# Graph attention on eight cores: adjacency units 2 to 29 loaded two at a time, from rows of 16 KB

## The chip, the cores and the metric

The kernel runs on all 8 cores of one Trainium2 chip. Each core works on its own slice, and no core waits for another inside the kernel. The metric is the device time of the slowest core in microseconds (us). An engine here is one of TensorE (PE, with its weight loads PEld), VectorE (DVE), ScalarE (ACT), GpSimd (POOL) and SyncE (SP). A transfer is carried out by 16 DMA engines of the core, whichever queue issued it.

## The reference

One graph attention layer with 4 heads, a residual and a layer norm, over N = 8192 nodes with 128 features; `adj` is a dense 8192 x 8192 float32 matrix of zeros and ones.

```python
h_prime = (x @ weight.T).reshape(n, heads, f_out)
alpha_src = jnp.sum(h_prime * att_src, axis=-1)
alpha_dst = jnp.sum(h_prime * att_dst, axis=-1)
C = alpha_src[None, :, :] + alpha_dst[:, None, :]
adj_t = adj_matrix.T[..., None]
tau = adj_t * jnp.exp(jnp.maximum(0.2 * C, C))
tau_sum = jnp.sum(tau, axis=1, keepdims=True)
att_weights = tau / tau_sum
z = jnp.einsum('mnh,nhf->mhf', adj_t * att_weights, h_prime)
out = layernorm(x + z.reshape(n, heads * f_out) + bias)
```

## The kernel before

Each core owns 1024 target nodes (8 blocks of 128) and needs the 8192 x 1024 slice of the adjacency that belongs to them, 32 MB of float32 in DRAM. The slice is cut into 32 **units** of 2 tiles of 128 source nodes (`UNITS` = 32, `UT` = 2), so one unit is 128 partitions x 2 x 1024 values: 8 KB of float32 for a partition in DRAM, 2 KB as fp8 in the core's memory. POOL's queue loads each unit with one `dma_start` that casts float32 to fp8 on the way (`load(u)`, L837 and L838); each load has a semaphore of its own, `a_loaded[u]`. Units 0 to 15 go to `adj_low`, units 16 to 31 to `adj_high`, which is the memory of `x_all` (the features, dead once h has been computed); the trace names the latter `x_all<-in_adj`. Units 0 and 1 are issued once x load 6 of 10 has landed (`X_BEFORE_ADJ`), units 2 to 15 once the last x load has landed, units 16 to 31 once PE and DVE have finished with `x_all`.

The work runs in two passes of 2 heads each over the 32 units, 64 steps k in all. For step k, three engines work in turn. DVE (L522, `compare`) and ACT (L392, `sign`) write a mask of 128 x 2 x 1024 for each of the two heads into one of `NMASK` = 9 buffers: which branch of the maximum holds. DVE then packs it with the adjacency unit (L533, `pack_unit(k)`): a shift and an AND on 32-bit words, 128 x 1024. In pass one `pack_unit` first waits for `a_loaded[k]`. PE (L354 and L358, `products`) multiplies the unit and its two masks with the prepared values of the source nodes, 48 matmuls for a unit. DVE also makes those values, for 4 units at once (L628 `low_parts`, L639 `product`, at k = 3, 7, 11, ...). In DVE's program step k is: the compares of unit k + 2 (`LEAD`), then, where due, `low_parts` and `product`, then `pack_unit(k)`; all of this order is fixed by hand. Pass two uses the same adjacency from memory. At its start ACT copies the sums of pass one out (L444 `evacuate`), and DVE finishes pass one between the steps k = 36 to 43 (`end_first_pass`).

SP loads the own rows of x for the residual (`x_res`, L261, 1024 rows of 512 B) behind unit 4 (`RES_BEHIND` = 4: it waits for `a_loaded[4]`). DVE adds the bias to it at step k = 26 (`BIAS_AT`, L707). In pass two POOL's queue also casts the values of later parts (`vals<-fbuf`, L861).

Of the kernel before, what the change touches and what calls it, by code (L numbers as in the profile page):

```python
# [14 lines left out]
P = 128  # L15
UT = 2


def gat_residual_layernorm(nc, xT, x_own, adj, weights, att_cols, bias, out):
# [8 lines left out]
    UNITS = TILES // UT  # L28
# [46 lines left out]
    ADJ_FIRST = 2  # L75
    X_BEFORE_ADJ = 6
    RES_BEHIND = 4
    ADJ_HALF = UNITS // 2
    WEIGHTS_AT = 10
    BIAS_AT = 26  # L80
    SUMS_AT = 1
# [20 lines left out]
    with ctx:  # L102
        def sb(name, shape, dt):
            return ctx.enter_context(nc.sbuf_tensor(name, shape, dt))

        def sem(name):
            return ctx.enter_context(nc.semaphore(name))


        x_all = sb("x_all", [P, N], F32)  # L110
        adj_low = sb("adj_low", [P, ADJ_HALF, UT, OWN], F8)
        adj_high = x_all[:, :].bitcast(F8).rearrange("p (u j m) -> p u j m", u=UNITS - ADJ_HALF, j=UT)

        def adj_unit(u):
            return adj_low[:, u, :, :] if u < ADJ_HALF else adj_high[:, u - ADJ_HALF, :, :]

# [55 lines left out]
        bias_loaded = sem("bias_loaded")  # L172
        res_loaded = sem("res_loaded")
        x_loaded = [sem(f"x_loaded{i}") for i in range(len(XLOADS))]
        a_loaded = [sem(f"a_loaded{i}") for i in range(UNITS)]
        out_stored = sem("out_stored")

        pool_const = sem("pool_const")
# [70 lines left out]
        def factors(n, t0, t1):  # L249
            return fbuf[:, n % NF, t0 * HP:t1 * HP, :, :].rearrange("p (t h) k v -> p t (h k v)", t=t1 - t0)  # L250
# [3 lines left out]
        @block.sync  # L254
        def _(sp):
            sp.dma_start(att_in[:, :], att_cols).then_inc(att_loaded, 16)
            for i in range(len(XLOADS)):
                sp.dma_start(x_all[:, starts[i]:starts[i + 1]], xT[:, starts[i]:starts[i + 1]]).then_inc(x_loaded[i], 16)  # L258
            sp.dma_start(bias_bc[:, :], bias.partition_broadcast(P)).then_inc(bias_loaded, 16)
            sp.wait_ge(a_loaded[RES_BEHIND], 16)  # L260
            sp.dma_start(x_res[:, :, :], x_own.rearrange("(b p) f -> p b f", p=P)).then_inc(res_loaded, 16)  # L261
            out_t = out.rearrange("(b p) f -> p b f", p=P)
            scaled = 0
            for e, (b0, nb) in enumerate(GROUPS):
                if e < SCALAR_NORMS:
                    scaled += nb
                    sp.wait_ge(y_scaled, scaled)
                else:
                    sp.wait_ge(y_ready, e - SCALAR_NORMS + 1)
                sp.dma_start(out_t[:, b0:b0 + nb, :], y[:, b0:b0 + nb, :]).then_inc(out_stored, 16)  # L270
            sp.wait_ge(out_stored, 16 * len(GROUPS))
# [111 lines left out]
        def _(act):  # L383
# [44 lines left out]
            def high_parts(n):  # L428
                if n >= NV:
                    act.wait_ge(units_done, PART_UNIT[n - NV + 1])  # L430
                act.wait_ge(f_ready, n)
                tiles = PART_TILES[n]
                nc.scalar.copy(vals[:, n % NV, 0, 0:tiles, :], factors(n, 0, tiles)).then_inc(hi_ready, 1)  # L433
# [20 lines left out]
            for k in range(EARLY_SIGNED, TOTAL):  # L454
# [5 lines left out]
                elif k + 3 in PART_UNIT[3:CAST_FROM]:  # L460
                    high_parts(PART_OF[k + 3])
                if k == WEIGHTS_AT + 1:
                    act.wait_ge(weights_shifted, 1)
# [22 lines left out]
        def _(dve):  # L486
# [38 lines left out]

            def pack_unit(k):
                if k < UNITS:
                    dve.wait_ge(a_loaded[k], 16)
                dve.wait_ge(compared, k + 1)
                dve.wait_ge(signs_ready, k + 1)  # L530
                flags = mask_words[:, k % NMASK, :, :]
                adj_words = adj_unit(k % UNITS).rearrange("p j m -> p (j m)").bitcast(I32)
                nc.vector.scalar_tensor_tensor(flags, flags, SIGN_SHIFT,  # L533
                                               adj_words.unsqueeze(1).to_broadcast([P, HP, UT * OWN // 4]),
                                               ALU.logical_shift_right, ALU.bitwise_and).then_inc(masks_ready, 1)
# [6 lines left out]
            for c in range(CHUNKS):  # L542
# [28 lines left out]
                if c == FIRST_PACK:  # L571
                    pack_unit(0)
# [69 lines left out]
            def compare_unit(k):  # L642
                if k >= TOTAL:
                    return
                if k >= NMASK:
                    dve.wait_ge(units_done, k - NMASK + 1)
                if k == UNITS:
                    dve.wait_ge(dbc_scalar, 5)
                    dve.wait_ge(dbc_vector, 3)
                compare(k, vector_pairs(k)).then_inc(compared, 1)  # L650
# [41 lines left out]
            product(1)  # L692
            dve.wait_ge(negated, 2)
            pack_unit(1)
            low_parts(1)
            product(2)

            for k in range(2, TOTAL):
                compare_unit(k + LEAD)
                if k == WEIGHTS_AT:  # L700
                    dve.wait_ge(dcol_copied, BLKS // CH)
# [7 lines left out]
                if k + 1 in PART_UNIT[2:PARTS]:  # L709
                    n = PART_OF[k + 1]  # L710
# [107 lines left out]
        @block.gpsimd  # L818
        def _(pool):
            nc.gpsimd.memset(ident[:, :], 0.0)  # L820
            nc.gpsimd.memset(head_of[:, :], 1.0).then_inc(pool_const, 1)
            pool.wait_ge(pool_const, 1)
            nc.gpsimd.affine_select(out=ident[:, :], in_=ident[:, :], compare_op=ALU.not_equal, fill=1.0, base=0,
                                    pattern=[[-1, P]], channel_multiplier=1)

            nc.gpsimd.affine_select(out=head_of[:, :], in_=head_of[:, :], compare_op=ALU.is_ge, fill=0.0, base=0,
                                    pattern=[[-FO, HEADS]], channel_multiplier=1).then_inc(pool_const, 1)
            pool.wait_ge(pool_const, 2)
            nc.gpsimd.affine_select(out=head_of[:, :], in_=head_of[:, :], compare_op=ALU.is_ge, fill=0.0, base=FO - 1,
                                    pattern=[[FO, HEADS]], channel_multiplier=-1).then_inc(consts_ready, 1)  # L830

            nc.gpsimd.tensor_copy(mx_scale[:, :], ident[0:MAXIMA, 0:MAXIMA]).then_inc(pool_const, 1)
            pool.wait_ge(pool_const, 3)
            nc.gpsimd.tensor_scalar(mx_scale[:, HEADS:HEADS + 1], mx_scale[:, HEADS:HEADS + 1], 1.0 / TOP, None, ALU.mult).then_inc(scale_ready, 1)
            nc.gpsimd.memset(halfpow[:, :], -0.5).then_inc(half_ready, 1)

            def load(u):  # L837
                pool.dma_start(adj_unit(u), adj[u]).then_inc(a_loaded[u], 16)  # L838

            pool.wait_ge(x_loaded[X_BEFORE_ADJ], 16)  # L840
            for u in range(ADJ_FIRST):
                load(u)
            pool.wait_ge(x_loaded[len(XLOADS) - 1], 16)
            for u in range(ADJ_FIRST, ADJ_HALF):
                load(u)
            pool.wait_ge(s_copied, CHUNKS)
            nc.gpsimd.memset(hq[:, :, FO], 1.0).then_inc(ones_set, 1)


            pool.wait_ge(reduced, len(XLOADS))  # L850
            pool.wait_ge(h_ready, CHUNKS)
            pool.wait_ge(dbc_ready, 2 * HEADS)
            for u in range(ADJ_HALF, UNITS):
                load(u)


            for n in range(CAST_FROM, PARTS):
                pool.wait_ge(f_ready, n)
                pool.wait_ge(units_done, PART_UNIT[n - NV + 1])
                tiles = PART_TILES[n]  # L860
                pool.dma_start(vals[:, n % NV, 0, 0:tiles, :], factors(n, 0, tiles)).then_inc(hi_cast, 16)  # L861

            pool.wait_ge(half_ready, 1)
            for e, (b0, nb) in enumerate(GROUPS):
                pool.wait_ge(var_ready, e + 1)
                nc.gpsimd.tensor_tensor(rstd[:, b0:b0 + nb], rstd[:, b0:b0 + nb], halfpow[:, b0:b0 + nb], ALU.pow).then_inc(rstd_ready, 1)
# [36 lines left out]
```

## Time and profile before

| what | us |
|---|---|
| median of 3 runs | 237.72 (236.36 to 239.14) |
| the profiled execution's own time | 239.62 |
| its span, slowest core (core 0), first to last instruction | 237.9 |
| spans of the 8 cores | 237.9, 236.4, 236.5, 236.5, 236.5, 234.5, 237.0, 236.9 |
| granted TensorE clock, mean of each core | 0.977 to 0.988 |

The profiled execution took 1.7 us more than its span, and 1.9 us more than the median of the runs. All positions in time below are counted from the start of the span of core 0. Rows that name a transfer by KB give the size at its destination; for the adjacency the source is four times that.

### The profile page before, as it was taken

Reading aid. Unit: us, or ns where it says so; the run is one execution under the profiler, and the core shown is the slowest. Engines: PE = TensorE matmul, PEld = TensorE weight load, DVE = VectorE, ACT = ScalarE, POOL = GpSimd, SP = SyncE. Lnnn points to the kernel's source line nnn. Section 1 sums busy time; section 2 is a strip of 40 time slices with the busy share of each in tenths; the row PEclk is TensorE's granted clock in tenths of the full one; section 3 lists DMA queues with packets and bytes.
Section 4 is the critical chain, followed back from the end, with each engine's and each line's share of the span. In section 5 each row is a group of like instructions: output and inputs, shape, how many; then the busy total and the mean of one; then the engine's idle time right before and its main releaser. Section 6 shows DMA issues by size and latency. Waiting matters only on the chain.

```text
span 237.9 us, 7378 instructions; the slowest of 8 cores (234.5 to 237.9 us)
## 1 busy us (share of the span) xinstructions
PE 213.1 (90%) x3301; PEld 204.2 (86%) x3301; DVE 213.0 (90%) x321; ACT 195.9 (82%) x220; POOL 27.6 (12%) x55
## 2 busy tenths in 40 slices
PE   7998988799999898989889799979899999999930
PEld 7787657699998798979889799979899999999930
DVE  2479989999987989797989999999999999998693
ACT  2359967799999899979697599999999999992240
POOL 2018729300000000000000000000000000000011
PEclk9999999999999999999999999999999999999995
DMA  5998999999999999999992202020202020200002
GB/s 114 274 322 72 79 79 79 90 92 105 93 98 84 87 86 83 87 85 87 84 76 22 48 3 47 3 48 3 45 3 50 4 45 8 43 3 3 0 25 66
DMA packets 9632, 16.20 MB, mean 68 GB/s; under 512 B 1024, under 2 KB 3328, under 8 KB 9600
## 3 DMA queue, kind: packets, MB, share of 16 engines
q0 software_dynamic: 5616, 10.28, 48.4%
q1 hardware_dynamic: 3840, 5.31, 8.6%
q8 instruction: 26, 0.43, 0.8%
q10 hardware_dynamic: 144, 0.13, 0.2%
q14 instruction: 6, 0.05, 0.1%
HBM read 38.47 MB, written 0.52 MB: 164 GB/s over the span
## 4 chain that ended last, share of the span: by engine, by line
DVE 33%; DMA 25%; PE 21%; issue 10%; POOL 4%; SPq 3%; another core or an unknown queue 2%; POOLq 0%; DVEq 0%; ACT 0%
DMA adj_low<-in_adj 21%; PE ps L358 14%; DVE mask L522 11%; DVE mask L533 10%; PE ps L354 7%; DMA x_all<-in_xT 5%; POOL adj_low L838 3%; DVE vals L628 3%; DVE fbuf L639 3%; SPq L258 3%; DVE hp L660 1%; DVE hp L737 1%; DVE stats L686 0%; POOLq L102 0%
## 5 line engine op out<-in xcount | busy, mean ns | idle before, releaser
L358 PE MATMUL ps<-vals,mask 128*128 128x132 f16 x2048 | 180.9, 219 | 0.0
L392 ACT ACTIVATE mask<-d_bc,s_all 128x1024 fp8e4<-128x1024 f32 x158 | 166.7, 1152 | 0.0
L358 PEld LDWEIGHTS ps<-vals,mask 128*128 128x128 fp8e4 x2048 | 159.0, 96 | 0.0
L354 PE MATMUL ps<-vals,adj_low 128*128 128x132 f16 x512 | 90.1, 221 | 6.1 <-DVE mask L533 5.9
L354 PE MATMUL ps<-vals,x_all 128*128 128x132 f16 x512 | 90.0, 221 | 5.4 <-DVE mask L533 5.4
L522 DVE TENSOR_SCALAR mask<-d_bc,neg_s 128x1024 fp8e4<-128x1024 f32 x98 | 70.8, 749 | 0.0
L354 PEld LDWEIGHTS ps<-vals,adj_low 128*128 128x128 fp8e4 x512 | 49.1, 96 | 7.6 <-DVE mask L533 4.6
L354 PEld LDWEIGHTS ps<-vals,x_all 128*128 128x128 fp8e4 x512 | 49.2, 96 | 6.5 <-DVE mask L533 6.4
L533 DVE SCALAR_TENSOR_TENSOR mask<-mask,x_all 128x1024 int32<-128x1024 int32 x32 | 39.0, 1224 | 5.2 <-DMA x_all<-in_adj 5.0
L533 DVE SCALAR_TENSOR_TENSOR mask<-mask,adj_low 128x1024 int32<-128x1024 int32 x32 | 39.0, 1220 | 2.4 <-DMA adj_low<-in_adj 2.4
L861 POOL DMA_DIRECT2D vals<-fbuf x7 | 3.7, 527 | 154.4 <-DVE fbuf L639 142.3
L304 PEld LDWEIGHTS ps<-w_rhs,x_all 128*128 128x128 f32 x128 | 17.2, 208 | 3.1 <-issue 2.0
L639 DVE TENSOR_TENSOR fbuf<-hp,e 128x1056 f32<-128x1056 f32 (+1 forms) x16 | 19.5, 1219 | 0.0
L628 DVE TENSOR_TENSOR vals<-fbuf,vals 128x1056 f16<-128x1056 f32 (+1 forms) x16 | 19.5, 1220 | 0.0
L304 PE MATMUL ps<-w_rhs,x_all 128*128 128x132 f32 (+1 forms) x128 | 18.5, 302 | 1.1 <-ACT hp L407 1.1
L433 ACT CAST vals<-fbuf 128x1056 f16<-128x1056 f32 (+1 forms) x9 | 9.2, 1020 | 7.6 <-DVE fbuf L639 5.7
L545 DVE TENSOR_REDUCE x_top<-x_all 128x1 f32<-128x1024 f32 (+1 forms) x10 | 10.0, 1004 | 3.3 <-DMA x_all<-in_xT 3.3
L838 POOL DMA_DIRECT2D adj_low<-in_adj x16 | 10.5, 670 | 15.3 <-DMA x_all<-in_xT 15.3
L407 ACT COPY hp<-ps 128x528 f32<-128x528 f32 x16 | 9.4, 624 | 2.6 <-PE ps L304 2.6
L481 ACT COPY hp<-ps 128x198 f32<-128x198 f32 x8 | 2.6, 323 | 10.2 <-PE ps L338 10.2
L838 POOL DMA_DIRECT2D x_all<-in_adj x16 | 8.9, 590 | 3.5 <-PE ps L291 3.5
L291 PE MATMUL ps<-x_all,w_rhs 128*128 128x512 f32 x16 | 8.2, 624 | 0.0
(87 smaller groups left out, 73.2 us busy)
## 6 DMA issues: line engine op xcount, KB each, us to landing
adj_low<-in_adj POOLq DMA_DIRECT2D x16, 256.0 KB, 29.9
x_all<-in_adj POOLq DMA_DIRECT2D x16, 256.0 KB, 67.7
x_all<-in_xT SPq DMA_DIRECT2D x6, 512.0 KB, 10.9
vals<-fbuf POOLq DMA_DIRECT2D x7, 264.0 KB, 2.9
x_all<-in_xT SPq DMA_DIRECT2D x4, 256.0 KB, 8.6
x_res<-in_x_own SPq DMA_DIRECT2D x1, 512.0 KB, 34.5
out<-y SPq DMA_DIRECT2D x2, 192.0 KB, 2.0
w_in<-in_weights ACTq DMA_DIRECT2D x1, 128.0 KB, 2.9
```

Of the source, the lines that this page charges most:

```text
L304: last = nc.tensor.matmul(ps[:, HBANK + (2 * c + j // 2) % HBANKS, j % 2 * HSTEP:j % 2 * HSTEP + cols], x_all[:, t * P:(t + 1) * P], w_rhs ...
L354: nc.tensor.matmul(ps[:, b, HP * 2 * PW:SETS * 2 * PW].rearrange("p (l h v) -> p l h v", l=2, h=HP), adj_unit(u)[:, j, m], v.rearrange("p ...
L358: last = nc.tensor.matmul(ps[:, b, h * 2 * PW:(h + 1) * 2 * PW].rearrange("p (l w) -> p l w", l=2), mask8[:, k % NMASK, h, j, m], v[:, :, ...
L392: return nc.scalar.activation(mask8[:, k % NMASK, h, j, :], d_bc[:, i * HP + h, :], ACT.Sign, bias=s_all[:, at:at + 1], saturate=False)
L407: nc.scalar.copy(hp[:, :, c * CH * RW:(c + 1) * CH * RW].rearrange("p s (t w) -> p t s w", t=CH), tiles[:, :, 0:ROW].rearrange("p t (s w) ...
L433: nc.scalar.copy(vals[:, n % NV, 0, 0:tiles, :], factors(n, 0, tiles)).then_inc(hi_ready, 1)
L522: last = nc.vector.tensor_scalar(mask8[:, k % NMASK, h, j, :], d_bc[:, i * HP + h, :], neg_s[:, at:at + 1], 0.5, ALU.is_gt, ALU.subtract, ...
L533: nc.vector.scalar_tensor_tensor(flags, flags, SIGN_SHIFT, adj_words.unsqueeze(1).to_broadcast([P, HP, UT * OWN // 4]), ALU.logical_shift_ ...
L545: nc.vector.tensor_reduce(x_top[:, loads:loads + 1], x_all[:, starts[loads]:starts[loads + 1]], axis=AX.X, op=ALU.max, apply_absolute_valu ...
L628: nc.vector.tensor_tensor(vals[:, n % NV, 1, 0:tiles, :], factors(n, 0, tiles), vals[:, n % NV, 0, 0:tiles, :], ALU.subtract).then_inc(lo_ ...
L639: nc.vector.tensor_tensor(fbuf[:, n % NF, 0:shape[1], :, :], hq[:, q, :].unsqueeze(2).to_broadcast(shape), e12[:, q, :].unsqueeze(3).to_br ...
L838: pool.dma_start(adj_unit(u), adj[u]).then_inc(a_loaded[u], 16)
```

## The change

Units 2 to 29 are loaded in 14 pairs; units 0, 1, 30 and 31 are still loaded alone, so there are 18 loads in place of 32. The host lays the adjacency out so that the two units of a pair (2m, 2m + 1) stand side by side in each partition's row: 16 KB in one run for a pair load, 4 KB at the destination; a load of one unit takes half of such a row, 8 KB out of each 16 KB. The semaphores are now one for each load, and `pack_unit(k)` and the wait ahead of `x_res` look up the load that holds their unit (`ADJ_LOAD_OF`). The order and the conditions of the issues stay. The split between the two halves of memory falls at load 9 (unit 16).

```diff
+    ADJ_LOADS = [1, 1] + [2] * ((UNITS - 4) // 2) + [1, 1]
+    ADJ_START = [sum(ADJ_LOADS[:n]) for n in range(len(ADJ_LOADS) + 1)]
+    ADJ_LOAD_OF = [n for n, units in enumerate(ADJ_LOADS) for _ in range(units)]
...
-        a_loaded = [sem(f"a_loaded{i}") for i in range(UNITS)]
+        a_loaded = [sem(f"a_loaded{i}") for i in range(len(ADJ_LOADS))]
...
-            sp.wait_ge(a_loaded[RES_BEHIND], 16)
+            sp.wait_ge(a_loaded[ADJ_LOAD_OF[RES_BEHIND]], 16)
...
-                    dve.wait_ge(a_loaded[k], 16)
+                    dve.wait_ge(a_loaded[ADJ_LOAD_OF[k]], 16)
...
-            def load(u):
-                pool.dma_start(adj_unit(u), adj[u]).then_inc(a_loaded[u], 16)
+            def load(n):
+                u, units = ADJ_START[n], ADJ_LOADS[n]
+                half = adj_low[:, u:u + units, :, :] if u < ADJ_HALF else adj_high[:, u - ADJ_HALF:u - ADJ_HALF + units, :, :]
+                pool.dma_start(half, adj[u // 2, :, u % 2:u % 2 + units, :, :]).then_inc(a_loaded[n], 16)
 
             pool.wait_ge(x_loaded[X_BEFORE_ADJ], 16)
-            for u in range(ADJ_FIRST):
-                load(u)
+            for n in range(ADJ_FIRST):
+                load(n)
             pool.wait_ge(x_loaded[len(XLOADS) - 1], 16)
-            for u in range(ADJ_FIRST, ADJ_HALF):
-                load(u)
+            for n in range(ADJ_FIRST, ADJ_LOAD_OF[ADJ_HALF]):
+                load(n)
...
-            for u in range(ADJ_HALF, UNITS):
-                load(u)
+            for n in range(ADJ_LOAD_OF[ADJ_HALF], len(ADJ_LOADS)):
+                load(n)
...
-        a = adj[order, mine].reshape(n // (UT * P), UT, P, own).transpose(0, 2, 1, 3)
+        a = adj[order, mine].reshape(n // (2 * UT * P), 2, UT, P, own).transpose(0, 3, 1, 2, 4)
```

## Rows read from the trace of the kernel before

**Rows 1.** The page, part 1: busy us, share of the span, instructions.

```profile
PE 213.1 (90%) x3301; PEld 204.2 (86%) x3301; DVE 213.0 (90%) x321; ACT 195.9 (82%) x220; POOL 27.6 (12%) x55
```

**Rows 2.** Busy time in stretches: stretch and length, then each engine, clock, DMA.

```profile
core 0: us, PE busy (x) PEld busy (x) DVE busy (x) ACT busy (x) POOL busy (x), PEclk, DMA share, GB/s
45.00:130.00 85.00, 78.66 (x1330) 77.01 (x1328) 77.45 (x87) 79.31 (x77) 0.00 (x0) 1.00 0.98 85
130.00:172.00 42.00, 38.56 (x666) 37.89 (x663) 42.00 (x56) 38.62 (x43) 2.11 (x4) 1.00 0.15 28
...
172.00:228.00 56.00, 55.95 (x968) 55.83 (x966) 52.97 (x75) 45.83 (x49) 2.31 (x4) 1.00 0.09 17
```

**Rows 3.** Waits of the whole span: total us, times, longest us.

```profile
PE ps L354 <- DVE mask L533: 11.3, 13, 1.5
...
DVE mask L533 <- DMA x_all<-in_adj: 5.0, 7, 1.4
ACT hp L444 <- PE ps L338: 4.1, 1, 4.1
...
DVE mask L533 <- DMA adj_low<-in_adj: 2.4, 3, 1.4
```

**Rows 4.** DVE's instructions around units 26 to 31, in order of time.

```profile
113.41 1.22 DVE L707 TENSOR_TENSOR x_res<-x_res,bias_bc 128x1024 f32<-128x1024 f32 x1
114.55 1.22 DVE L533 SCALAR_TENSOR_TENSOR mask<-mask,x_all 128x1024 int32<-128x1024 int32 x1
...
118.68 1.22 DVE L533 SCALAR_TENSOR_TENSOR mask<-mask,x_all 128x1024 int32<-128x1024 int32 x1
...
121.15 1.22 DVE L533 SCALAR_TENSOR_TENSOR mask<-mask,x_all 128x1024 int32<-128x1024 int32 x1
...
123.69 1.23 DVE L533 SCALAR_TENSOR_TENSOR mask<-mask,x_all 128x1024 int32<-128x1024 int32 x1 [0.67 <-DMA x_all<-in_adj]
...
126.73 1.23 DVE L533 SCALAR_TENSOR_TENSOR mask<-mask,x_all 128x1024 int32<-128x1024 int32 x1 [0.48 <-DMA x_all<-in_adj]
...
131.53 1.22 DVE L533 SCALAR_TENSOR_TENSOR mask<-mask,x_all 128x1024 int32<-128x1024 int32 x1
```

**Rows 5.** Line 838, issues of units 0 and 1, then of units 26 and 27.

```profile
L838 POOL DMA_DIRECT2D adj_low<-in_adj x2: 543/860/1178, 16.9 to 18.1; - x2
...
DMA to landing us min/median/max: 8.1/9.5/10.9
...
L838 POOL DMA_DIRECT2D x_all<-in_adj x2: 667/696/725, 39.8 to 40.5; - x2
DMA to landing us min/median/max: 74.5/75.8/77.0
```

**Rows 6.** DMA queue lines of four stretches: 7:17, 100:120, 124.5:128.5 and 131:220 us.

```profile
q1 hardware_dynamic: 852, 3.00, 99.9%
...
q0 software_dynamic: 900, 1.63, 102.6%
...
q0 software_dynamic: 83, 0.14, 35.4%
...
q0 software_dynamic: 1008, 1.89, 11.4%
```

**Rows 7.** The page, DMA: bytes from DRAM; issues of x_res and `vals<-fbuf`.

```profile
HBM read 38.47 MB, written 0.52 MB: 164 GB/s over the span
...
vals<-fbuf POOLq DMA_DIRECT2D x7, 264.0 KB, 2.9
...
x_res<-in_x_own SPq DMA_DIRECT2D x1, 512.0 KB, 34.5
```

**Rows 8.** SP's issues and ACT's instructions, in order of time.

```profile
39.67 0.38 SPq L261 DMA_DIRECT2D x_res<-in_x_own  x1
...
46.23 10.50 ACT L392 ACTIVATE mask<-d_bc,s_all 128x1024 fp8e4<-128x1024 f32 x10
56.63 1.06 ACT L433 CAST vals<-fbuf 128x1056 f16<-128x1056 f32 x1
```

## The prediction

> **What bounds the kernel now.** I read the busy shares first [rows 1]: PE and DVE are both at 90%, ACT at 82%, so no single engine explains the time and the stretches have to be told apart. The stretches [rows 2] show three regimes. From 45 to 130 us (pass one) nobody is full: PE 78.7, DVE 77.5 and ACT 79.3 of 85 us, while the DMA engines are at 0.98. From 130 to 172 us DVE is busy for 42.00 of 42 us. From 172 to 228 us PE is busy for 55.95 of 56 us. The waits [rows 3] name the link in the first stretch: `pack_unit` (L533) waited for adjacency loads 10 times, 5.0 + 2.4 = 7.4 us, and PE in turn waited 11.3 us in 13 pieces for L533. So pass one from unit 12 on runs at the pace at which units land, and what DVE loses there is handed on whole: behind it DVE has no idle time in which to catch up until 172 us, and PE then runs full to its end. A microsecond won or lost at the last pack of pass one (131.5 us [rows 4]) is a microsecond of the result. The pace itself: unit 1, issued at 18.1, landed 10.9 later at 29.0; unit 27, issued at 40.5, landed at 117.5 [rows 5]. That is 26 units in 88.5 us, 3.40 us for 1 MB of float32.
>
> **What the change doesn't touch.** The bytes are the same: 32 x 1,048,576 B, 33.6 of the 38.47 MB that the core reads [rows 7]. POOL issues 18 loads in place of 32; unit 27 was issued 77 us before it landed [rows 5], so the queue is always many loads deep and fewer issues are worth nothing. The four single loads keep rows of 8 KB in pieces 16 KB apart.
>
> **Term 1, two units land together.** A pack of an even unit now waits for its odd neighbour too. Take the pair 26 and 27 at the old rate. Its landing is that of unit 27, 117.5. Pack 26 ran at 114.55 and pack 31 at 131.53 [rows 4]; between them lie waits of 0.67 and 0.48, so 16.98 - 1.15 = 15.8 us of DVE's own work. Pack 31 would run at 117.5 + 15.8 = 133.3, that is 1.8 us late. The same sum from the pair 28 and 29 (landed at 123.67, just ahead of pack 29 at 123.69; pack 28 ran at 121.15; 131.53 - 121.15 - 1.15 = 9.2) gives 132.9, 1.4 us late, so 26 and 27 decide: **+1.8 us**. It is not 3.4 us (one whole unit) because DVE takes less than 3.4 us for a unit and has the odd one at hand without a wait. Behind DVE's wait stand its next compares and, at every fourth step, `low_parts` and `product`; PE waits for the pack, as it does now. ACT's masks run ahead of it: 10 mask instructions and a cast, four units' share, take 10.5 + 1.06 us less a small overlap [rows 8], under 2.9 us a unit.
>
> **Term 2, the transfer of a row.** Four stretches of the DMA queues [rows 6] give the price of a row; 16 engines' time in a stretch is 16 times its length, and packets of 4 B at 0.02 us each are taken off. From 100 to 120 us: 1.026 x 320 = 328 us for 800 rows (and 100 small packets), **408 ns** for a row of 8 KB at the source. In the tail, 124.5 to 128.5: 0.354 x 64 = 22.7 us for 69 rows (and 14 small), 324 ns: the same row when the load on memory has thinned out. From 131 to 220: 0.114 x 1424 = 162 us for 896 rows of `vals<-fbuf` (and 112 small), 179 ns for a row of 4.2 KB float32 that is cast too, though its source is the core's own memory. The last two give 145 ns for 3,968 more bytes, 299 ns for 8,192 B, and so about 25 ns that a row costs whatever its length. Of 408 ns, then, 25 are per row, 299 per byte, and 84 are stall, of which the trace doesn't say whether it goes by rows or by bytes. A row of 16 KB against two of 8 KB (816 ns):
> - stall by bytes: 25 ns saved, 3%.
> - a straight line through the rates under full load: 7 to 17 us moved 3.00 MB of x in rows of 4 KB, 300 GB/s, or 218 ns a row and engine; 100 to 120 moved 1.63 x 4 MB from DRAM, 326 GB/s, 402 ns a row. 8 KB more cost another 368, so 16 KB cost 770 in place of 804: 4.2%.
> - stall by rows: 25 + 84 = 109 ns, 13%.
> - nothing, if it is not the engine's time for a row that limits but what memory gives: 0%.
>
> I take 3.6%, the middle of the first two, since they rest on rows nearest to this transfer. It applies to the 88.5 us up to the landing of the pair 26 and 27: 88.5 x 0.036 = 3.2 us earlier. **Sum: +1.8 - 3.2 = -1.4 us.** In general the result moves by 1.8 - 88.5 r, r being the share by which the time of a unit's transfer falls; it is nothing at r = 2.0%.
>
> The cover ends at DVE: without any wait for a load it gains 7.4 us and no more, which r = 10% reaches. PE could follow: it did 968 matmuls in the 56 us in which it was full [rows 2], so the 48 of a unit take 2.8 us; ACT, too, is under 2.9 against the 3.4 of now. Its wait at `evacuate` (4.1 us [rows 3]) is for PE's end of pass one, which moves with the rest.
>
> **Term 3, x_res.** Its 64 packets for each engine took 34.5 us [rows 7], 0.54 us each, since each waits its turn behind an adjacency row. It now starts when unit 5 has landed, about one unit (3.4 us) later than 39.67 [rows 8], and each packet stands behind a row that takes up to 0.4 us longer: 43.1 + 64 x 0.94 = 103. It is wanted at 113.4 [rows 4], less the gain. Nothing on the path; if a packet cost over 1.1 us, DVE would wait at L707.
>
> **Two rules weighed.** The units land 3.40 us apart while many of them are queued [rows 5]. The Trainium skill ("DMA: Bandwidth & Descriptors", Anatomy of one DMA) gives a DMA of this queue a constant 2.0 us beside its bytes; taken a load at a time that would make 4.4 us for a unit and 6.8 for a pair, an estimate of a quarter saved. The trace speaks against it here: 3.40 is already less than 4.4, so such a constant lies under its neighbours. The source rate is 326 GB/s for this core while the seven others read as well [rows 6]. The Trainium skill ("HBM Reference", Specifications) gives two cores that share a memory domain about 358 GB/s each when both stream; by that the rate could rise by 9% at most, and if 326 is what that share yields in practice, r is 0. That is rival A below; the trace is for it in that the stall vanishes when the load thins out.
>
> **Rivals.**
> - *A, memory sets the rate; two units at once cost their wait.* r near 0, also the outcome if the hardware still cuts a row of 16 KB in two. For it: 84 ns of stall in each row under full load, none in the tail. Against it: rows of 8 KB reach 326 GB/s, rows of 4 KB 300, so length has counted so far, even if the x rows also lie 32 KB apart. It gives +1.8 (up to +2.1 where another pair decides): 239.5, slower than before. It decides wherever r is under 2.0%.
> - *B, the stall goes by rows.* r of 5 to 13%: -2.6 to -7.4, 230.3 to 235.1; at 7% it is -4.4, 233.3. For it: the row of 4 KB bore a stall too. Against it: memory answers by the byte, not by the row.
> - *C, long rows load the memory worse*, r of -1 to -3%, for instance because the rows that are read at one moment lie twice as far apart: +2.7 to +4.5, 240.4 to 242.2. No row speaks for it; only that the pattern isn't in the trace.
>
> **How the numbers follow.** The profiled execution took 239.62, 1.7 over its span; the moves are taken off the median of the runs, 237.72, since they concern the inside of the span. The forecast: 237.7 - 1.4 = 236.3 (r between 2 and 4.7%, 235.3 to 237.7), chance 0.40. A 0.28, B 0.22, C 0.10. The range leaves out C's greater part and the lower half of B: 231.8 to 240.2. About 1%, 2.4 us, is what a measurement of this kernel can tell from no change: faster than that needs r over 4.7%, B and a little of the forecast's edge, 0.27; slower needs r under -0.7%, C and some of A, 0.14; within it 0.59.
>
> **What would show it.** Packets of the adjacency: 14 x 128 of 4 KB and 4 x 128 of 2 KB at the destination in place of 4,096; if there are still 4,096, A holds. Their time under full load: 780 to 790 ns for the forecast, 816 and more for A, 700 to 760 for B. The landing of unit 27: 114.3 for the forecast, 117.5 for A. DVE's waits for loads: fewer (5 to 7) and longer (1 to 3 us), all ahead of even units, about 6 us in total for the forecast, 9 for A, under 3 for B. Pack 31 at 130.1 for the forecast. Pass two unchanged: DVE full, then PE full. x_res lands near 100 us. The prediction is wrong if the time moves while the landing of unit 27 doesn't, if DVE's waits vanish and another engine (ACT at its masks) takes them over, or if the loads' pace differs between the halves.

## The result: 0.7% slower, and what the profile after shows

| | before | after |
|---|---|---|
| median of the runs, us | 237.68 (20 runs, 236.36 to 239.14) | 239.25 (20 runs, 238.28 to 240.47) |
| ratio after / before | | 1.0074, 95% interval 1.0058 to 1.0090 |
| the profiled execution's own time, its span | 239.62, 237.9 | 239.32, 237.3 |

1.6 us slower, within what I had called no change and inside the range, but on the other side of the forecast (-1.4). The two profiled executions hide it, since the one of before took 1.9 us more than its median; a second profile of the same kernel stands below (first experiment), and that is the one to compare with. Some executions of a kernel fall into a slower state, 3 to 7% longer with some cores at a clock of 0.85 to 0.89: the ratios leave them out, the medians include them.

The page of after, parts 3 and 6 (queue: packets, MB, share of 16 engines; issues: count, KB at the destination, us to landing):

```profile
q0 software_dynamic: 3600, 10.28, 47.1%
...
adj_low<-in_adj POOLq DMA_DIRECT2D x7, 512.0 KB, 34.5
x_all<-in_adj POOLq DMA_DIRECT2D x7, 512.0 KB, 68.3
...
adj_low<-in_adj POOLq DMA_DIRECT2D x2, 256.0 KB, 9.6
x_all<-in_adj POOLq DMA_DIRECT2D x2, 256.0 KB, 88.7
x_res<-in_x_own SPq DMA_DIRECT2D x1, 512.0 KB, 55.0
```

The 14 pair loads are there, and so are their long rows: 1,792 rows of 4 KB and 512 of 2 KB, 16 small packets for each of 25 loads and 896 rows of `vals` make 3,600 (5,616 before). So the change does what it says. The waits, answering to [rows 3]:

```profile
PE ps L358 <- DVE mask L537: 11.7, 12, 1.7
...
DVE mask L537 <- DMA adj_low<-in_adj: 6.0, 3, 3.2
...
DVE mask L537 <- DMA x_all<-in_adj: 3.1, 3, 2.0
```

Six waits for loads in place of ten, up to 3.2 us each in place of 1.4, all ahead of even units. The total on this core, 9.1 us, is what rival A foretold (9), but the total doesn't settle it: the mean over the eight cores is 7.4 us, between A and the forecast (6). The waits of the second profile of before are 7.5 us on its slowest core and 5.5 us on the mean, so the change added about 1.9. DVE around unit 26, and the landing of its pair (issued at 35.4, landed 79.7 later), answering to [rows 4, 5]:

```profile
115.06 1.23 DVE L537 SCALAR_TENSOR_TENSOR mask<-mask,x_all 128x1024 int32<-128x1024 int32 x1 [0.36 <-DMA x_all<-in_adj]
...
119.20 1.22 DVE L537 SCALAR_TENSOR_TENSOR mask<-mask,x_all 128x1024 int32<-128x1024 int32 x1
...
130.72 1.21 DVE L537 SCALAR_TENSOR_TENSOR mask<-mask,x_all 128x1024 int32<-128x1024 int32 x1
```

```profile
DMA to landing us min/median/max: 73.8/76.8/79.7
```

Pack 26 starts the moment its pair has landed, and pack 31 follows 130.72 - 115.06 = 15.7 us later; the working of term 1 had 15.8.

### The profile page after: what moved, and what is told of

The parts are those of the page before. It is cut to its first block, busy times and chain, and to the rows that moved or that the text cites. A ratio compares the mean times of both kernels' runs of the same rounds, so it can differ in the third digit from the quotient of the medians.

```text
span 237.3 us, 7364 instructions; the slowest of 8 cores (234.3 to 237.3 us)
## 1 busy us (share of the span) xinstructions
PE 212.2 (89%) x3301; PEld 204.2 (86%) x3301; DVE 212.4 (90%) x321; ACT 196.3 (83%) x220; POOL 19.0 (8%) x41
## 4 chain that ended last, share of the span: by engine, by line
DVE 29%; PE 26%; DMA 25%; issue 7%; ACT 5%; SPq 3%; another core or an unknown queue 2%; POOL 2%; POOLq 0%; DVEq 0%; ACTq 0%
DMA adj_low<-in_adj 20%; PE ps L362 17%; DVE mask L537 10%; PE ps L358 9%; DVE mask L526 8%; DMA x_all<-in_xT 5%; ACT mask L396 4%; DVE vals L632 3%; DVE fbuf L643 3%; SPq L262 2%; POOL adj_low L845 1%; DVE hp L664 1%; DVE hp L741 1%; ACT vals L437 1%
## 5 line engine op out<-in xcount | busy, mean ns | idle before, releaser
L537 DVE SCALAR_TENSOR_TENSOR mask<-mask,x_all 128x1024 int32<-128x1024 int32 x32 | 38.8, 1219 | 3.1 <-DMA x_all<-in_adj 3.1
L845 POOL DMA_DIRECT2D adj_low<-in_adj x9 | 6.1, 686 | 14.8 <-DMA x_all<-in_xT 14.8
L281 PEld LDWEIGHTS ps<-zeros 128*128 128x128 f16 x48 | 4.6, 138 | 1.6 <-DVE zeros L498 1.1
## 6 DMA issues: line engine op xcount, KB each, us to landing
adj_low<-in_adj POOLq DMA_DIRECT2D x7, 512.0 KB, 34.5
```

Source lines behind the costliest of these rows:

```text
L537: nc.vector.scalar_tensor_tensor(flags, flags, SIGN_SHIFT, adj_words.unsqueeze(1).to_broadcast([P, HP, UT * OWN // 4]), ALU.logical_shift_ ...
L845: pool.dma_start(half, adj[u // 2, :, u % 2:u % 2 + units, :, :]).then_inc(a_loaded[n], 16)
```

## The experiments

The first four kernels ran on one chip, on which before took 237.5 us, the others on three more, on which it took 239.2 to 239.8. Each ratio is against before on the same chip, with its 95% interval in brackets. Means over eight cores are worked out from the same rows on each core; each comes from one profiled execution. How far such means scatter shows in kernels whose units are all loaded alone in rows of 8 KB: on the first chip unit 27 lands at 113.7 in one and at 114.4 in the other.

**The kernel before once more.** No edit.

> The kernel before, once more, for the spans and granted clocks of its cores over many runs. Theory (units landing together cost DVE 1.8 us and the rate of transfer rises by only 1.8%, so the rest must lie in how the eight cores spread): ratio 1.000, slowest core about 236.0 us, and a mean clock like that of the changed kernel in its runs (0.977) at least in part of them. Rival (the changed kernel is slowed by its clock of 0.81 around 15 to 25 us, where before had 1.0): every run here has a clock of 0.987 or more.

237.36 us, ratio 0.9992 (0.9971 to 1.0012). In its profile the slowest core (core 1) has a span of 235.8 and a mean clock of 0.974, so the lower clock of after (0.972 to 0.979) isn't the change's doing, and costs nothing that shows. Its eight clocks (0.971 to 0.981) are like those of after, while the first profile of before had 0.977 to 0.988; so this profile is the one to hold against after. Its waits for loads, its DVE rows and the landing of unit 27 (issued at 38.8, landed 77.3 later, 116.0):

```profile
DVE mask L533 <- DMA x_all<-in_adj: 6.2, 6, 1.7
...
DVE mask L533 <- DMA adj_low<-in_adj: 1.3, 2, 1.1
```

```profile
113.78 1.23 DVE L533 SCALAR_TENSOR_TENSOR mask<-mask,x_all 128x1024 int32<-128x1024 int32 x1 [1.52 <-DMA x_all<-in_adj]
...
117.92 1.22 DVE L533 SCALAR_TENSOR_TENSOR mask<-mask,x_all 128x1024 int32<-128x1024 int32 x1
...
129.44 1.22 DVE L533 SCALAR_TENSOR_TENSOR mask<-mask,x_all 128x1024 int32<-128x1024 int32 x1
```

```profile
DMA to landing us min/median/max: 75.7/76.5/77.3
```

The mean over the eight cores: unit 27 lands at 113.7 here and at 113.8 in the changed kernel; pack 31 starts at 127.8 here and 129.6 there. **The landing didn't move, and the last pack of pass one is 1.8 us late**: term 1 is left and next to nothing stands against it. The forecast wanted the landing 3.2 us earlier. That r is exactly 0 isn't shown: unit 1 landed at 27.2 here and at 27.9 there, so the 26 units behind it took 86.5 and 85.9 us, 0.7% less. From 42 to 112 us, a stretch that holds nearly the whole of x_res in both, POOL's queue moved 5.69 MB here and 5.72 there (0.5% more; 5.66 and 5.68 in the next two kernels), as means over the cores. So r is about 0.5 to 1%, not 3.6%. From 98 to 112 us, with x_res landed in both, it was 1.15 against 1.19 MB, 3% more. So it isn't excluded that x_res, which in the changed kernel loads until 96 us, ate part of a larger gain; the pairs without x_res beside them weren't tried.

**The new layout, units loaded alone.**

```diff
-    ADJ_LOADS = [1, 1] + [2] * ((UNITS - 4) // 2) + [1, 1]
+    ADJ_LOADS = [1] * UNITS
```

> The new layout in DRAM, but all 32 units loaded alone, rows of 8 KB in steps of 16 KB. Theory (joint landing is the price): nothing waits for a neighbour and rows cost what they did, 408 ns; ratio 0.998 to 1.002. Rival (the layout itself loads the memory worse): ratio about 1.007 as in the changed kernel, rows over 408 ns.

237.65 us, ratio 1.0005 (0.9983 to 1.0027). Rows 16 KB apart cost nothing that shows.

**Pairs, with rows of 8 KB.**

```diff
-                pool.dma_start(half, adj[u // 2, :, u % 2:u % 2 + units, :, :])...
+                pool.dma_start(half, adj[u:u + units, :, :, :].rearrange("n p j m -> p n j m"))...
...
-        a = adj[order, mine].reshape(n // (2 * UT * P), 2, UT, P, own).transpose(0, 3, 1, 2, 4)
+        a = adj[order, mine].reshape(n // (UT * P), UT, P, own).transpose(0, 2, 1, 3)
```

> The layout of before, but units 2 to 29 loaded in pairs, each partition's part in two pieces of 8 KB: joint landing alone, with no longer rows. Theory: the full 1.8 us of joint landing and none of the rate, ratio 1.007 to 1.009, slower than or equal to the changed kernel. Rival (the price lies in the long rows or the layout): ratio 1.000 to 1.003.

239.77 us, ratio 1.0090 (1.0059 to 1.0121), 2.1 us. Landing together alone makes the whole of the change's loss. Against this kernel the changed one is 0.16% faster, 0.4 us, which is what the long rows are worth; the two intervals overlap, so it may be nothing, and by their widths it is hardly more than 0.5%, 1.2 us, where 3.2 were forecast.

**Rows of 4 KB.**

```diff
-                pool.dma_start(adj_unit(u), adj[u]).then_inc(a_loaded[u], 16)
+                pool.dma_start(adj_unit(u), adj[u].rearrange("j p m -> p j m")).then_inc(a_loaded[u], 16)
...
-        a = adj[order, mine].reshape(n // (UT * P), UT, P, own).transpose(0, 2, 1, 3)
+        a = adj[order, mine].reshape(n // (UT * P), UT, P, own)
```

> The other direction: 32 loads as before, each unit laid out by tile so that each partition's part is two pieces of 4 KB. If the rate follows the length of a row along the straight line of the prediction (218 ns for 4 KB), a unit takes 437 in place of 402 ns a row pair, 8.7%, and the result is +7.7 us, ratio 1.032; if only the 25 ns a row count, 6%, +5.4 us, 1.023. If memory sets the rate whatever the row: within 1 us, ratio 1.000 to 1.004.

239.46 us, ratio 1.0085 (1.0056 to 1.0114): 2.0 us, neither the 7.7 of the straight line, nor the 5.4 of the 25 ns alone, nor nothing. Unit 27 lands at 115.8 as the mean over the cores, 2.1 us behind the control: the length of a row does count here, by 2.2% of the way from unit 1. POOL's queue from 76 to 118 us, first the control, then after, then this kernel:

```profile
q0 software_dynamic: 1919, 3.50, 102.8%
```

```profile
q0 software_dynamic: 1013, 3.46, 97.6%
q1 hardware_dynamic: 382, 0.19, 2.4%
```

```profile
q0 software_dynamic: 3541, 3.41, 106.8%
```

Rows of 4 KB move 2.6% less than the control and take 106.8% of the engines' time in place of 102.8. The 97.6% of after stand beside 2.4% for x_res (q1), which still loads there, so they aren't idle time won. A share over 100% can only come from packets of one engine that overlap, so part of what a row costs by itself may pass while its neighbour moves; how much, this view doesn't say.

**Groups of four.** The kernel with pairs of 8 KB rows, and `ADJ_LOADS = [1, 1, 2] + [4] * 6 + [2, 1, 1]`.

> Layout and rows of 8 KB as before, but units 4 to 27 loaded four at a time (2, 3 and 28, 29 in pairs, 0, 1, 30, 31 alone). Theory (the last group of units that lands together sets the end, everything behind it runs at DVE's own pace): the sum made for the pair 26 and 27, made for the group 24 to 27 on the control's eight cores, gives +7.2 us, ratio 1.030. Rival (the price is one of many small waits, proportional to the loads that are joined: 14 pairs cost 2.1 us, 6 groups of four and two pairs some 2 to 4): ratio 1.008 to 1.017.

247.92 us, ratio 1.0361 (1.0334 to 1.0388). 8.6 us: the mechanism holds, the size was 1.4 us short. Packs 24 and 31 on the slowest core:

```profile
118.92 1.23 DVE L537 SCALAR_TENSOR_TENSOR mask<-mask,x_all 128x1024 int32<-128x1024 int32 x1 [1.79 <-DMA x_all<-in_adj]
...
139.98 1.22 DVE L537 SCALAR_TENSOR_TENSOR mask<-mask,x_all 128x1024 int32<-128x1024 int32 x1
```

Pack 24 starts at the landing of its group and pack 31 follows 21.1 us later; the same stretch in before is 131.53 - 107.82 less 2.39 of waits, 21.3. But the group itself lands late, 117.2 as the mean over the cores where unit 27 landed at 115.9 in the next but one kernel on the same chip. Why is open.

**Pairs only for units 2 to 15**, `[1, 1] + [2] * 7 + [1] * 16`, rows of 8 KB.

> Rows of 8 KB as before; units 2 to 15 in 7 pairs, units 16 to 31 alone. Theory: DVE waits more at units 10, 12 and 14, but gives it back by waiting less behind them, because it then still runs at the pace of the loads: 0.0 us, ratio 1.000. Rival (each joined landing costs its part): 7 of 14 pairs, half of 2.1 us, ratio 1.0045.

240.00 us, ratio 1.0025 (1.0006 to 1.0045). Between the two: clear of the 1.000 expected, and the rival's 1.0045 is the very edge of the interval. 0.6 us of the early waits isn't given back. Unit 27 landed at 116.4 here and at 115.9 in the next kernel, which is of that size but within the scatter of single profiles, so the cause stays open.

**One pair, 26 and 27**, `[1] * 26 + [2] + [1] * 4`.

> Rows of 8 KB as before; all units alone but 26 and 27, which are one pair. Theory: that pair is the last that decides, so it costs nearly all: +1.7 us, ratio 1.007. Rival (each joined landing costs its part): a fourteenth of 2.1 us, ratio 1.001.

241.09 us, ratio 1.0069 (1.0041 to 1.0097): a single joined pair near the end costs 1.7 us, as expected, and the interval excludes the rival's 1.001, that each joined landing costs an equal part. Pack 26 and pack 31 on its slowest core:

```profile
117.78 1.23 DVE L537 SCALAR_TENSOR_TENSOR mask<-mask,x_all 128x1024 int32<-128x1024 int32 x1 [3.36 <-DMA x_all<-in_adj]
...
133.44 1.22 DVE L537 SCALAR_TENSOR_TENSOR mask<-mask,x_all 128x1024 int32<-128x1024 int32 x1
```

15.7 us again. Behind one wait of 3.36 us DVE doesn't wait again, so it wins back what it would have waited later, and no more.

**Rates from DRAM, nothing else running.**

> Loads alone: no reference computed, the output is zeros. Each core casts 24 MB of its float32 slice to fp8 through POOL's queue in each of four stages, one behind the other, in rows of 4, 8, 16 and 32 KB (loads of 1, 1, 2 and 4 MB), then 4 MB through 8 partitions only, in rows of 16 KB. Theory (memory shared with other cores sets the rate): 319 to 330 GB/s in the stages of 8, 16 and 32 KB alike, some 2% less at 4 KB, row times in proportion to the bytes, and close to the bare 624 ns in the last stage, where half of the DMA engines ask for half of the bytes. Rival (each engine pays for each row): 326, 340 and 350 GB/s for 8, 16 and 32 KB, and rows of over 750 ns in the last stage, too. If the compute engines take part in what limits, all four rates lie above 330.

POOL's queue over 50 us of each of the first four stages (rows of 4, 8, 16, 32 KB), slowest core:

```profile
q0 software_dynamic: 4324, 4.17, 107.5%
...
q0 software_dynamic: 2315, 4.22, 104.0%
...
q0 software_dynamic: 1153, 4.21, 101.3%
...
q0 software_dynamic: 566, 4.12, 100.1%
```

Four times these MB in 50 us make 334, 338, 337 and 330 GB/s. The stages as a whole, 24 MB each, show it without the edges of a window; here is where the second to the fifth begin, each when the one before has landed (the first began at 1.25):

```profile
83.07 12.74 POOL L58 DMA_DIRECT2D buf<-in_adj  x24 [64.43 <-DMA buf<-in_adj]
162.95 6.34 POOL L58 DMA_DIRECT2D buf<-in_adj  x12 [67.14 <-DMA buf<-in_adj]
242.90 3.18 POOL L58 DMA_DIRECT2D buf<-in_adj  x6 [73.61 <-DMA buf<-in_adj]
321.75 2.20 POOL L66 DMA_DIRECT2D few<-in_adj  x4 [75.67 <-DMA buf<-in_adj]
```

They took 81.8, 79.9, 80.0 and 78.9 us, as means over the cores 81.6, 78.5, 78.0 and 77.1. So rows of 4 KB are 4% behind, and from 8 to 16 KB there is 0.6% to be had, not 3.6%. The rows themselves (the share of 16 engines' time, less the packets of 4 B, over the number of rows) take 210, 402, 787 and 1,589 ns: 16 KB takes 2.1% less than twice 8 KB, and the stage gets 0.6% shorter. The last stage missed what I expected: rows of 16 KB took 860 to 960 ns on the mean of a core, more than in the third stage. Its 8 partitions read adjoining 128 KB and its loads ran on more than 8 engines at a time (64% of 16 engines' time from 325 to 420 us), so it tells nothing on how much is asked for.

**Rates from the core's own memory.**

> Casts alone, the output is zeros: 16 MB of float32 in each of three stages from the core's own memory to its own memory, in pieces of 4, 8 and 16 KB, then 16 MB from DRAM in rows of 16 KB as a check, all through POOL's queue with the same cast. Theory (DRAM, not the DMA engine, sets 326 to 338 GB/s): rows without stall, 172, 322 and 624 ns, and rates of 380 to 405 GB/s in the first three stages, 330 in the last. Rival (the engine's own work on a cast row sets the rate): 326 to 340 GB/s in all four.

Pieces of 4, 8 and 16 KB (16, 14 and 14 us), then rows of 16 KB from DRAM (20 us), slowest core:

```profile
q0 software_dynamic: 1610, 1.60, 111.2%
...
q0 software_dynamic: 755, 1.45, 105.2%
...
q0 software_dynamic: 411, 1.49, 102.7%
...
q0 software_dynamic: 422, 1.55, 102.1%
```

400, 414 and 426 GB/s without DRAM (380 to 405 expected), 310 with it (330 expected; why it is under the 337 of the other probe is open). Without DRAM the rate does rise with the row, by 2.9% from 8 to 16 KB on this core, and two rows of 8 KB at the least take 20 ns more than one of 16 KB (2 x 322 - 624): that is the per-row cost of term 2, where 25 were worked out. It shows in the rate although these shares, too, are over 100%, so overlap alone doesn't hide it. The DMA engines can do 414 with rows of 8 KB; reading from DRAM, all eight cores at once, they stay at 310 to 338, and there longer rows bring next to nothing.

**The DVE steps that could go later.**

```diff
-    BIAS_AT = 26
+    BIAS_AT = 61
...
-                if 0 <= k - UNITS - ENDS_AT < FIRST_ENDS:
+                if 0 <= k - UNITS - ENDS_AT < FIRST_ENDS - 2:
                     end_first_pass(k - UNITS - ENDS_AT)
+                if k >= TOTAL - 2:
+                    end_first_pass(FIRST_ENDS - (TOTAL - k))
...
-            act.wait_ge(first_end, FIRST_ENDS)
+            act.wait_ge(first_end, FIRST_ENDS - 2)
```

> The kernel before with three DVE steps moved out of pass one and out of the stretch in which DVE is full: the bias into x_res (1.2 us, from step 26 to 61) and the last two steps of end_first_pass (0.7 and 1.1 us, from steps 42 and 43 to 62 and 63), where DVE leads PE by 2 to 5 us. x_res itself loads when it did. Theory (DVE's pace sets 130 to 172 us, and the bias in pass one was covered by waits for loads): -1.8 us from the two steps, nothing from the bias, ratio 0.992 to 0.993. Rival (PE is the bound there as well, or the moved steps hold up the end): 0.998 to 1.002.

239.38 us, ratio 0.9990 (0.9970 to 1.0010): the rival. In the control PE waits for L533 3 times, 2.0 us, between 130 and 172 us, 1.2 of it at unit 39, ahead of the moved steps; so at most 0.8 us lay behind them. In this kernel those later waits are gone, but 0.8 us came back at the end, since PE takes units 61 to 63 block by block and so wants pack 63 at unit 61 already. PE's waits between 212 and 223 us in this kernel:

```profile
PE ps L354 <- DVE mask L533: 0.8, 1, 0.8
```

A full DVE was not the whole price of that stretch: PE was only 2.0 us from full itself.

**The same, and x_res behind the adjacency.** `RES_BEHIND = 31` in addition.

> The same, and the load of x_res (0.52 MB in 1024 rows of 512 B) waits for unit 31 in place of unit 4, so that it no longer shares the DMA engines with the adjacency. Theory (bytes from memory set the pace of pass one): the units behind it land 0.52 MB / 326 GB/s = 1.6 us earlier and the result follows, ratio 0.985 to 0.987, 1.6 us under the kernel with the ends alone. Rival (memory has room for it, since its rows are small and of another queue): the same time as the kernel with the ends alone.

235.83 us, ratio 0.9841 (0.9822 to 0.9860), **faster than both kernels**: 3.6 us under the kernel with the ends alone, where bytes account for 1.6 by the estimate above (0.52 MB at 326 GB/s). Unit 29 lands at 117.9 as the mean over the cores, 121.5 without this edit: an earlier landing does pass into the result whole. x_res moved without the moved ends wasn't tried.

**x_res in rows of 4 KB**, from a layout with one run for each partition, still behind unit 4.

```diff
-            sp.dma_start(x_res[:, :, :], x_own.rearrange("(b p) f -> p b f", p=P))...
+            sp.dma_start(x_res[:, :, :], x_own)...
```

> The kernel before, but x_res comes from a layout with one run of 4 KB for each partition: 128 rows in place of 1024, the same 0.52 MB, still behind unit 4. Theory now: 8, 16 and 32 KB rows move at one rate, but very short ones do not, so that moving x_res away brought 3.6 us where its bytes account for 1.6; with long rows the other 2.0 us should come back, ratio 0.991 to 0.993. Rival (the 3.6 us came from elsewhere, for instance from the turns that the two queues take on each engine, which long rows also need): 0.998 to 1.000.

238.56 us, ratio 0.9968 (0.9949 to 0.9988): 0.8 us, less than half of the 2.0. It landed in 10.8 us in place of 34.5. So of the 3.6 us, 0.8 are the short rows and 1.6 the bytes, the latter by the estimate; the rest is open.

## Why the prediction was wrong

- **The bound and the link** held. Packs wait for landings, what is lost at pack 31 is the result's: 1.8 us there, 1.6 us in the medians; and 3.6 us gained at the landings in the last but one kernel were 3.6 us of its time.
- **Term 1** (+1.8) held: 1.7 for one pair alone, 2.1 for all pairs with rows of 8 KB, 15.7 us from pack 26 to 31 where 15.8 were worked out. That the last pair decides was right in the main; pairs in the low half alone cost 0.6.
- **Term 2 failed** (-3.2), and with it the sign. It was sized 3.6% and measured 0.5 to 1% in the kernel, 0.6% with the loads alone, and 0.4 us of the result between the two kernels with pairs. The case that the prediction named as a sign of being wrong came about: the time moved and the landing of unit 27 didn't. The packets did what the working said: 624 ns at the least for a row of 16 KB, and from 98 to 112 us 765 to 790 ns on the average of a core, where 780 to 790 were forecast. The wrong step was to turn the time of a packet into a rate, as if the engines' time were what limits. From the core's own memory the saving does show (414 to 426 GB/s); read from DRAM by eight cores it hardly does. What in the reading from DRAM takes the saving away isn't shown, nor whether x_res beside the pairs had a part in it. [rows 6] held a warning: 102.6% of 16 engines' time is more than there is, so packets overlap, and the time of one isn't the time that it adds.
- The second estimate in it, the straight line through 300 and 326 GB/s, compared two kinds of transfer: features without a cast, rows 32 KB apart, from a start-up stretch, against the adjacency. Adjacency in rows of 4 KB runs 2 to 4% behind, not 8, and from 8 KB on the line goes flat.
- **Rival A** was the outcome, at 0.28, its price 239.5 against 239.25 measured. It said that the rate is what memory gives. The last two probes speak for it: 414 GB/s from the core's own memory, 310 to 338 from DRAM. That other cores' reads are the cause wasn't tried: no run had a core reading alone. The Trainium skill ("HBM Reference", Specifications) puts the share of a core at about 358 GB/s with both cores of a domain streaming; 330 to 338 here is 6 to 8% under that. As a cap it left 10% of room over 326, of which the 338 of the loads alone used 4%.
- The constant 2.0 us of a DMA was rightly left out of the sum: loads of 1, 2 and 4 MB at the source ran at 338, 337 and 330 GB/s, queued. The Trainium skill ("DMA: Bandwidth & Descriptors", Anatomy of one DMA) has it beside the bytes of one DMA; while loads queue, no such step of 2.0 us shows here.
- **Term 3** held: x_res landed at 41.3 + 55.0 = 96.3 (103 forecast) ahead of its use at 113.5. That its transfer takes time from the adjacency I had as no term at all, since the change doesn't touch it; moving it was worth 3.6 us, more than the term that was forecast for the long rows.

## What to carry to other kernels

Before time saved in a transfer's packets is booked, ask what limits the transfer. Look at the share of the engines' time: over 100% means that packets overlap, and then only the rate in bytes counts, measured for the same kind of transfer from the same memory under the same load. Where a consumer runs at the pace of its loads, joining two loads puts its first step at the landing of the second; add the consumer's own work from there to the end of the stretch, and what this exceeds the old end by is the price. One joined pair near the end cost 1.7 us, where fourteen cost 2.1. If the source's rate is the bound, take other bytes out of that stretch.

## What was not expected of the hardware

The stall in a row read from DRAM under full load goes by its bytes. With the loads alone, the mean time of a row less the least, as means over the cores, is 39 ns at 4 KB (211 - 172), 76 at 8 KB (398 - 322), 159 at 16 KB (783 - 624) and 345 at 32 KB (1,571 - 1,226), about 10 ns for each KB. And 512-byte rows of 0.52 MB, on another queue, held up the adjacency by 3.6 us, more than twice their bytes' worth.
